# Down projection of a gated cross-attention block on one core: how its first and last blocks are cut, and which engine forms the gate stage's last but one item

**Profile.** The page is one execution under the profiler, slowest core; times in us unless marked ns, Lnnn a source line. Parts: engine busy times, 40 slices in busy tenths (PEclk is TensorE's granted clock), DMA queues, the critical chain, the costliest instruction groups (busy, mean ns, idle before and its releaser), DMA issues. The chain is left out here.

```text
span 848.4 us, 20088 instructions
## 1 busy us (share of the span) xinstructions
PE 739.7 (87%) x8151; PEld 445.4 (53%) x8151; DVE 757.7 (89%) x825; ACT 680.9 (80%) x1094; POOL 475.1 (56%) x225
## 2 busy tenths in 40 slices
PE   8898896777777769999999999999999999559977
PEld 6564371212222126676767677777666777425334
DVE  4899639899999978999999999999999995758967
ACT  3454449899999979898999999999998934759973
POOL 1333463000000010999999999999999997414500
PEclk9999999999999989999999999999999999879999
DMA  9773579999998628668867896878877794000014
GB/s 296 238 238 113 157 193 237 285 273 269 204 237 189 231 87 249 173 195 273 260 192 219 241 289 205 226 210 276 261 189 202 242 327 140 2 2 1 1 51 148
DMA packets 94987, 165.88 MB, mean 196 GB/s; under 512 B 10160, under 2 KB 37552, under 8 KB 94384
## 3 DMA queue, kind: packets, MB, share of 16 engines
q1 hardware_dynamic: 94896, 164.60, 67.2%
HBM read 142.81 MB, written 42.73 MB: 219 GB/s over the span
## 5 line engine op out<-in xcount | busy, mean ns | idle before, releaser
L1019 POOL TENSOR_TENSOR e<-e,recip 128x1792 f32<-128x1792 f32 (+3 forms) x128 | 367.9, 2920 | 19.2 <-DVE recip L1050 19.2
L971 ACT ACTIVATE e<-psY 128x512 f32<-128x512 f32 x512 | 296.4, 647 | 33.5 <-PE psY L904 27.7
L1037 DVE TENSOR_REDUCE partial<-e 128x128 f32<-128x4096 f32 (+1 forms) x80 | 283.3, 3561 | 6.9 <-ACT e L971 6.9
L904 PE MATMUL psY<-arena 128*128 128x128 bf16 x2048 | 200.4, 221 | 0.0
L904 PEld LDWEIGHTS psY<-arena 128*128 128x128 bf16 x2048 | 149.0, 98 | 73.7 <-issue 26.7
L707 ACT ACTIVATE copies<-ps_max 128x1024 bf16<-128x1024 f32 x189 | 175.7, 1058 | 3.3 <-PE ps_max L686 3.3
L900 PE MATMUL psY<-shift,minus 128*128 128x512 bf16 x396 | 152.9, 386 | 10.5 <-PEq L641 5.5
L723 DVE TENSOR_TENSOR high<-copies,high 128x3072 bf16<-128x3072 bf16 x63 | 110.1, 1747 | 0.4 <-ACT copies L707 0.4
L1010 POOL MEMSET ones_w<- 96x128 bf16 x1 | 0.2, 207 | 176.1 <-POOLq L641 176.1
L718 DVE TENSOR_TENSOR high<-ps_max,high 128x1024 bf16<-128x1024 f32 x63 | 76.6, 1216 | 4.9 <-PE ps_max L686 4.9
L920 PE MATMUL psX<-e,arena 128*32 128x128 f32 x2048 | 76.5, 288 | 2.3 <-issue 1.3
(11 more groups left out here) (173 smaller groups left out, 1008.2 us busy)
## 6 DMA issues: line engine op xcount, KB each, us to landing
arena<-k_stack SPq DMA_DIRECT2D x264, 256.0 KB, 3.3
arena<-q_stack SPq DMA_DIRECT2D x64, 256.0 KB, 4.4
arena<-in_x_dram SPq DMA_DIRECT2D x8, 1024.0 KB, 10.3
k_stack<-parts SPq DMA_DIRECT2D x24, 256.0 KB, 3.1
q_stack<-parts SPq DMA_DIRECT2D x24, 256.0 KB, 3.0
k_stack<-k_stack SPq DMA_DIRECT2D x4, 1536.0 KB, 20.5
q_stack<-q_stack SPq DMA_DIRECT2D x4, 1536.0 KB, 15.4
arena<-in_ctx_dram SPq DMA_DIRECT2D x4, 1024.0 KB, 6.2
```

What stands on the lines that cost most here:

```text
L904: last = nc.tensor.matmul(bank[:, j * P:(j + 1) * P], ks[:, i % KRING, b * P:(b + 1) * P], qs[:, h, b * P:(b + 1) * P], start=False, stop= ...
L971: nc.scalar.activation(e_at(p, half * HB, (half + 1) * HB).rearrange("p q z i -> p z q i"), ps[n % SCORES][:].rearrange("p (z q i) -> p z ...
L1019: nc.gpsimd.tensor_tensor(part, part, by_pairs(recip[:, r % 2, :], share), ALU.mult).then_inc(pool_scaled, 1)
L1037: nc.vector.tensor_reduce(partial[:, :, k, :], e[:, t:t + n].rearrange("p t q z i -> p q i t z"), AX.XY, ALU.add).then_inc(sum_done, 1)
```

**Starting point.**

- median of 3 executions: 848.89 us (843.67 to 851.2)
- profiled execution, its own time: 850.6 us
- span of the profiled execution: 848.4 us
- mean granted TensorE clock: 0.978
- VectorE busy: 757.7 us (89% of the span)
- TensorE busy: 739.7 us (87%)
- ScalarE busy: 680.9 us (80%)
- GpSimd busy: 475.1 us (56%)

**Reference program.**

```python
def _act_fake_quant(x, clip_factor):
    scale = sigmoid(clip_factor) * max(abs(x)) / 127.0
    return clip(round(x / scale), -128.0, 127.0) * scale

# x: 8 x 512 tokens x 256; w_gate, w_up: 704 x 256; w_down: 256 x 704
xq   = _act_fake_quant(layernorm(x), clip_x)
gate = einsum('bsh,ih->bsi', xq, _weight_fake_quant(w_gate))
up   = einsum('bsh,ih->bsi', xq, _weight_fake_quant(w_up))
h    = _act_fake_quant(silu(gate) * up, clip_down)       # one scale for all of h
x    = x + tanh(g_ffn) * einsum('bsi,hi->bsh', h, _weight_fake_quant(w_down))
```

**Patch.** The product of item 42 (of 0 to 43) goes from GpSimd to VectorE. The first block of the down projection is rounded and clipped in four token tiles over all six items, where it was two groups of three items over all tokens, and its matmuls wait tile by tile. The row of output scales is formed in the down projection's program block, behind the first block's clips, where it was the last operation of the gate stage. The last block's results are reported by TensorE and scaled, summed and stored in three parts (two tiles, one, one) where it was two of two tiles, and its last tile is written to another slot of PSUM.

```diff
--- before.py
+++ after.py
@@ -1330,7 +1330,7 @@
 
             def by_pool(k):
 
-                return k % PAIR_ITEMS in POOL_I
+                return k % PAIR_ITEMS in POOL_I and k != ITEMS - 2
 
             def counts(k):
 
@@ -1434,8 +1434,6 @@
                     step(nc.vector.tensor_scalar(h_scale[:, 1:2], h_scale[:, 0:1], 1.0 / QMAX, None, ALU.mult))
                     step(nc.vector.reciprocal(h_scale[:, 2:3], h_scale[:, 1:2]))
 
-                    step(nc.vector.tensor_scalar(row[:], wd_row[:], h_scale[:, 1:2], tanh_g[:, 1:2], ALU.mult, ALU.mult))
-
                 @block.gpsimd
                 def _(pool):
 
@@ -1503,13 +1501,29 @@
 
                 return slice(a % size, a % size + z - a)
 
+            def tokens(t):
+
+                return slice(t * P, (t + 1) * P)
+
+            LAST_SLOT = 0
+
+            def place(n, t0, t1):
+
+                slot = LAST_SLOT if n == NB - 1 and t0 == TB - 1 else n % 4
+                return psD[:, slot, t0 * D:t1 * D]
+
+            ENDS = ((0, 2), (2, 3), (3, 4))
+            row_ready = sem("f_row_ready")
             psD = e3.enter_context(nc.psum_tensor("psD", [P, 4, 2 * BANK], F32))
             with nc.Block() as block:
                 @block.scalar
                 def _(act):
-                    for n in range(NB):
+                    for t in range(TB):
+                        nc.scalar.activation(hi[:, 0:IC, tokens(t)], hs[:, 0:IC, tokens(t)], ACT.Copy,
+                                             scale=h_scale[:, 2:3]).then_inc(s["h_rounded"], 1)
+                    for n in range(1, NB):
                         if n >= 2:
-                            act.wait_ge(s["hq_ready"], n - 1)
+                            act.wait_ge(s["hq_ready"], TB + n - 2)
                         for a, z in halves(n):
                             nc.scalar.activation(hi[:, in_ring(a, z, PAIR_ITEMS)], hs[:, a:z], ACT.Copy,
                                                  scale=h_scale[:, 2:3]).then_inc(s["h_rounded"], 1)
@@ -1523,68 +1537,77 @@
 
                     HALF = TB // 2
 
-                    def scaled(n, half):
-
-                        if half == 0:
-                            dve.wait_ge(s["down_ready"], n + 1)
-                        t = slice(n * TB + HALF * half, n * TB + HALF * (half + 1))
+                    def scaled(n, part, t0, t1):
+
+                        if part == 0 or n == NB - 1:
+                            dve.wait_ge(s["down_ready"], n + part + 1 if n == NB - 1 else n + 1)
+                        t = slice(n * TB + t0, n * TB + t1)
                         nc.vector.tensor_tensor(
-                            xn[:, t, :], psD[:, n % 4, half * BANK:(half + 1) * BANK].rearrange("p (t d) -> p t d", d=D),
-                            row[:].rearrange("p (a d) -> p a d", a=1).to_broadcast([P, HALF, D]), ALU.mult
+                            xn[:, t, :], place(n, t0, t1).rearrange("p (t d) -> p t d", d=D),
+                            row[:].rearrange("p (a d) -> p a d", a=1).to_broadcast([P, t1 - t0, D]), ALU.mult
                         ).then_inc(s["down_used"], 1)
 
-                    def summed(n, half):
-
-                        dve.wait_ge(s["down_used"], 2 * n + half + 1)
-                        t = slice(n * TB + HALF * half, n * TB + HALF * (half + 1))
+                    def summed(n, part, t0, t1):
+
+                        dve.wait_ge(s["down_used"], 2 * n + part + 1)
+                        t = slice(n * TB + t0, n * TB + t1)
                         nc.vector.tensor_tensor(xn[:, t, :], xn[:, t, :], x2[:, t, :], ALU.add).then_inc(s["sum_ready"], 1)
 
-                    for n in range(NB):
-                        (a, middle), (_, z) = halves(n)
-                        if n == 0:
-                            clipped(a, middle, 1)
-                            a = middle
+                    for t in range(TB):
+                        dve.wait_ge(s["h_rounded"], t + 1)
+                        nc.vector.tensor_scalar(hq[:, 0:IC, tokens(t)], hi[:, 0:IC, tokens(t)], -QMAX - 1.0, QMAX,
+                                                ALU.max, ALU.min).then_inc(s["hq_ready"], 1)
+                    nc.vector.tensor_scalar(row[:], wd_row[:], h_scale[:, 1:2], tanh_g[:, 1:2], ALU.mult, ALU.mult
+                                            ).then_inc(row_ready, 1)
+                    for n in range(1, NB):
+                        (a, _), (_, z) = halves(n)
                         if n >= 4:
                             dve.wait_ge(s["down_ready"], n - 3)
-                        clipped(a, z, 2 * n + 2).then_inc(s["hq_ready"], 1)
-                        if n:
-                            scaled(n - 1, 0)
-                            scaled(n - 1, 1)
-                            summed(n - 1, 0)
-                            summed(n - 1, 1)
-
-                    scaled(NB - 1, 0)
-                    summed(NB - 1, 0)
-                    scaled(NB - 1, 1)
-                    summed(NB - 1, 1)
+                        clipped(a, z, TB + 2 * n).then_inc(s["hq_ready"], 1)
+                        if n == 1:
+                            dve.wait_ge(row_ready, 1)
+                        for half in range(2):
+                            scaled(n - 1, half, half * HALF, (half + 1) * HALF)
+                        for half in range(2):
+                            summed(n - 1, half, half * HALF, (half + 1) * HALF)
+
+                    for part, (t0, t1) in enumerate(ENDS):
+                        scaled(NB - 1, part, t0, t1)
+                        summed(NB - 1, part, t0, t1)
 
                 @block.tensor
                 def _(pe):
                     spin(nc, 6, psD[:, 3, 0:BANK], wd_T[:, 0, 0:P], wd_T[:, 0:2, :])
                     for n in range(NB):
-                        pe.wait_ge(s["hq_ready"], n + 1)
+                        if n:
+                            pe.wait_ge(s["hq_ready"], TB + n)
                         if n >= 4:
                             pe.wait_ge(s["down_used"], 2 * (n - 3))
                         for t in range(TB):
+                            if n == 0:
+                                pe.wait_ge(s["hq_ready"], t + 1)
+                            if (n, t) == (NB - 1, TB - 1):
+                                pe.wait_ge(s["down_used"], 2 * (LAST_SLOT + NB // 2 + 1))
                             for j in range(IC - 1):
                                 k = (halves(n)[0][0] + j) % RING
-                                nc.tensor.matmul(psD[:, n % 4, t * D:(t + 1) * D], hq[:, k, t * P:(t + 1) * P],
+                                nc.tensor.matmul(place(n, t, t + 1), hq[:, k, t * P:(t + 1) * P],
                                                  wd_T[:, j, :], start=j == 0, stop=False)
                             rows = slice(n % 2 * IL, (n % 2 + 1) * IL)
                             k = (n // 2 * PAIR_ITEMS + IC - 1) % RING
-                            last = nc.tensor.matmul(psD[:, n % 4, t * D:(t + 1) * D], hq[rows, k, t * P:(t + 1) * P],
+                            last = nc.tensor.matmul(place(n, t, t + 1), hq[rows, k, t * P:(t + 1) * P],
                                                     wd_T[rows, IC - 1, :], start=False, stop=True)
-                        last.then_inc(s["down_ready"], 1)
+                            if t + 1 == TB or n == NB - 1 and t:
+                                last.then_inc(s["down_ready"], 1)
 
                 @block.sync
                 def _(sp):
                     for n in range(NB):
-                        for half in range(2):
-                            sp.wait_ge(s["sum_ready"], 2 * n + half + 1)
-                            c, b0 = n * TB // B, n * TB % B + 2 * half
-                            t = n * TB + 2 * half
-                            sp.dma_start(o_v[c, :, b0:b0 + 2, :], xn[:, t:t + 2, :]).then_inc(written, 16)
-                    sp.wait_ge(written, 16 * 2 * NB)
+                        for part, (t0, t1) in enumerate(ENDS if n == NB - 1 else ((0, 2), (2, 4))):
+                            sp.wait_ge(s["sum_ready"], 2 * n + part + 1)
+                            c, b0 = n * TB // B, n * TB % B
+                            sp.dma_start(o_v[c, :, b0 + t0:b0 + t1, :], xn[:, n * TB + t0:n * TB + t1, :]
+                                         ).then_inc(written, 16)
+                    sp.wait_ge(written, 16 * (2 * NB + 1))
 
 
 def flamingo_block(nc, x, ctx_in, g_x, g_f, wq, bq, wk, bk, wv, bv, wo, bo, clip_x, clip_d, wg, wu, wd, out):
```

**Effect.** About level: a run takes 0.34% less time than it did.

The changed kernel takes 845.17 us (median of 20 executions, 841.25 to 849.86), the kernel before 847.87 us (20 executions, 843.67 to 852.65). The ratio is 0.9966 with a 95% interval of 0.995 to 0.9982: 2.9 us less, 1.5 to 4.2. The forecast was 1.0 us less.

The account below looks back on a forecast made before the run. Only the last 45 us of 848 change, bounded in turn by VectorE, a chain from last maximum to first clipped block, TensorE, then VectorE and a store; 0.5 - 0.4 - 0.1 - 0.7 - 0.3 = -1.0 us gives 847.9, range 844.5 to 851.0.

Parts of the forecast that it names:

- Item 42 on VectorE: Tail of the gate stage: VectorE gets one more product of 0.75 us with only 0.14 idle, +0.5 us.
- The row of scales off the chain between the maximum and the first rounding: Turn to the down projection: the 0.41 us row, last work ahead of the stage's end, moves behind the clips, -0.4 us.
- First block by tiles: Start of the down projection: block 0 about 0.9 us sooner, block 1 rounded about 0.5 later against that; about 0.1 left.
- block 1's rounding had been just in time before: Start of the down projection, kernel before: given as why only about 0.1 of block 0's 0.9 us is left.
- VectorE's end: Last block: its first part runs in VectorE's 0.97 us idle time, six operations in one row end at about 845.2, -0.7 us.
- Last store with half the bytes: End of the kernel: the last store has half the bytes, estimated -0.3 us.
- the one on the clock: Blocks 0 and 1: if waits between first tiles kept TensorE's clock low, some 3.5 us more; with VectorE's extra item about 852.

**Why the forecast held in direction and was too small in size.**

The kernel went from 847.87 to 845.17 us, ratio 0.9966 (0.995 to 0.9982), some 2.9 us less where 1.0 was forecast. The main cause is the end of the last block: TensorE reports its first two tiles as soon as they are done, so VectorE works on them beside the last two tiles. From the last matmul to the span's end the kernel before took 5.30 us, the changed one 4.07; with the early report but the old cut in two parts it took 4.27. No other term that the profiles show is as large.

The forecast time, 847.9 us, lies 2.7 us above the measured 845.17. 1.0 of them is its base: it started from 848.89, the median of three executions, where 20 gave 847.87. The other 1.7 are what the change took off the median beyond the forecast 1.0.

Term by term, from VectorE's product of the gate stage's item 41 (the last operation that the change can't have touched) to the span's end, 44.94 us before and 43.33 after, with the forecast first:

- *Item 42 on VectorE, +0.5.* Right: +0.43, both with this move as the only change (8.46 us from item 41's product to ScalarE's first rounding instead of 8.03) and in the changed kernel. GpSimd had finished it in time before, so this part of the change is a loss.
- *The row of scales off the chain between the maximum and the first rounding, -0.4.* Right: -0.44, with 0.68 us from the reciprocal to ScalarE's first rounding instead of 1.12.
- *First block by tiles, -0.1.* The mechanism was right: block 1 is set there by ScalarE's rounding, neither by the spin (the six matmuls that nothing reads) nor by block 0. With half the spin block 0 started 1.1 us sooner and block 1 at the same 6.84 us behind ScalarE's first rounding; with two token pieces instead of four block 1 came at 6.51. The size was off, -0.31 (7.15 us before, 6.84 after): the forecast took four pieces of about 0.9 us each in a row instead of two of 1.53, 0.5 us more; they came 0.83 and 1.48 apart, 0.37 more. Its remark that block 1's rounding had been just in time before doesn't hold either: block 1 was clipped at 817.07 + 0.83 = 817.90 us and its first matmul started at 818.64, 0.74 later, because TensorE was still at block 0. Out of this slack ScalarE's extra 0.37 us are paid; with the 0.06 us from clip to matmul that leaves the 0.31. Block 0 itself came 1.2 us sooner where 0.9 was forecast (2.48 us behind the first rounding instead of 3.69), and gained nothing by it. The Trainium skill's page "ScalarE: Activation LUTs" (section "What ACT_TABLE_LOAD costs") gives an ACTIVATE with a pointer operand 280 ns and 0.833 ns per element, and an overlap of about 93 ns for one behind another; the trace agrees, with 920 ns for a piece of 768 elements and 0.83 us from one to the next.
- *VectorE's end, -0.7.* Nearly right: from the last matmul to VectorE's last operation 2.77 us before and 1.98 after, -0.79, or -0.85 counted from block 1. Six operations behind one another bind VectorE there, as forecast: from the second on they come without a gap, and the last two tiles were done at 843.93 us, before the third operation started.
- *Last store with half the bytes, -0.3.* Measured -0.44 from VectorE's end to the span's end; the stores' time to landing is 2.2 us for 256 KB and 1.7 for 128. By the fit on the Trainium skill's page "DMA: Bandwidth & Descriptors" (section "Anatomy of one DMA — SWDGE (gpsimd) path"), which is for another issuing path, 128 KB less would be 0.3 us, an estimate; the measured difference is larger and decides.

These terms make 0.43 - 0.44 - 0.31 - 0.85 - 0.44 = -1.61 us where 1.0 was forecast. The step that failed is the one on the clock. The forecast saw a risk in the *changed* kernel alone: TensorE would meet waits between the first tiles and stay at the low clock (1.2 GHz) through blocks 0 and 1. It is the other way round: the kernel before had the idle time, 0.95 us between the spin and block 0, and the change takes it away. Call the rounding of the first block in two groups over all tokens the old start, and that in four token tiles the new one. In one profile with the old start the clock stayed at 1.2 GHz for 6.8 us instead of 3.4, TensorE having idled 1.17 us ahead of block 0, and block 1 came 8.61 us behind the first rounding instead of 7.15. With half the spin, and so 2.23 us of idle time, the old start took 9.72 us, the new start 6.84: idle time of that length costs the old start 2.6 us. The new start has slack as well: in a kernel with the new start and the old end, two slow tiles (1.27 and 1.23 us for five matmuls) still let block 1 start at 6.83 us, because ScalarE was the later one.

Two things come on top of the 1.6 us. The first is measured: 0.4 us of the gain lie outside the span, which an execution exceeds by 2.18 us before and by 1.80 after. What this time holds isn't shown. It is no one part of the change: with the new end alone it was 1.86 us, with everything but the new end 1.98.

The second can be bounded only: the old start with the full spin showed 7.15 us in three profiles and 8.61 in one, so 1.46 us in some part of the executions; if it were a quarter of them, that would add 0.4 us. All together that is 2.4 us, inside the measured 1.5 to 4.2. How often executions really lose this time was not shown. Their granted clocks are a hint that it isn't rare: the mean was 0.9768 in 23 executions of the kernel before and 0.9767 in 12 with the new end alone, both with the old start, and 0.9790 in 20 of the changed kernel and 0.9788 in 12 with everything but the new end, both with the new start. A difference of 0.0021 over some 845 us is an estimated 3.5 us more at the low clock; but up to half of it can be the time behind the last matmul, where the clock falls too (0.70 over the last 4.6 us before, 0.87 over the last 4.0 after), and single executions lie between 0.970 and 0.982. The rest of the measured 2.9 us may be scatter: executions of the same kernel spread over 9 us, and in the profiles most of that spread lies in front of the changed part.

**What to carry to other kernels.**

Let an engine report a last block's first half as soon as it is done; cut finer only where the consumer isn't already busy without a gap. Where a stage behind a pause starts with matmuls, count the idle time between the matmuls that only keep TensorE busy and the first real ones as a possible cost at the low clock, and prefer the order of work that leaves none. For terms below the spread of the executions, measure in the trace from the last operation that the change can't have touched.

**What was not expected of the hardware.**

The low clock that begins about the start of the spin (the matmuls that nothing reads, ahead of the down projection) had no fixed length. It lasted 3.4 us in the three profiles where TensorE idled 0.95 us between spin and block 0, 6.8 us in the one where it idled 1.17 us, and over 9.7 us with half the spin, where it idled 2.23 us; in the five profiles with the first block by tiles, with at most 0.16 us idle, it lasted about 3.4 us. That long idle time prolongs it is shown by halving the spin, in one profile each of the old and the changed kernel. Whether the step from 0.95 to 1.17 us does is not: the 1.17 us are themselves a result, as the low clock set in 0.26 us after the spin's start there, so that the spin was done sooner (2.50 us instead of 2.72). A late start by itself prolonged nothing where TensorE didn't idle: in one kernel with the first block by tiles the first 0.9 us of the spin were at full clock, in another the whole spin was at 1.2 GHz, and the low clock lasted about 3.4 us in both. The Trainium skill's page "TensorE: Matmul & The Clock Gate" (section "What's actually happening") says that the same kernel shows more or fewer slow matmuls from run to run; the traces agree as far as they go: none of block 0's matmuls was slow in two profiles of the kernel before, and more than two tiles were in the kernel that differs from it only in its end. No kernel was seen in both ways here.

Cutting ScalarE's work finer cost less than its single durations say: four roundings of 0.92 us took 3.41 us together.
